# First feed-forward of a macaron layer: second product by Strassen's identity in tiles 1 to 7, with streamed first weights

### What does this kernel compute?

```python
def ffn(x, W_fc, W_proj):                 # (S, 1024), (4096, 1024), (1024, 4096)
    h = square(relu(x @ W_fc.T))
    y = h @ W_proj.T
    mem = zeros_like(y); count = 0        # five steps of a spiking neuron
    for _ in range(5):
        mem = 0.9 * mem + y - (mem > 1)
        count += (mem > 1)
    return count / 5

x = x + 0.5 * ffn(layernorm(x))
x = x + attention(layernorm(x))           # causal, 16 heads of 64, biases
x = x + 0.5 * ffn(layernorm(x))
```

### What does the change do?

In tiles 1 to 7 the first feed-forward's second product is done as seven products of half-size blocks, 32 matmuls each. VectorE makes the sums of blocks of h (`s5`, `s1`, `s2`, `s6`) and, once, of the weights (`weights`), and combines the products (`c12` to `c22`). The buffers of the sums of weights (`f1t`) lie where the first weights lay: these are written back during tiles 0 and 1 and streamed from tile 2 on, in 16 units of 512 KB a tile, through three buffers. x is loaded, updated and stored by quarters (256 tokens by 512 features). From tile 2 on there is one buffer of transposed tokens instead of two, one block of x to normalize from instead of two, and the normalized blocks of both norms share two buffers. ReLU goes to one buffer `r`, Square from there to h. The functions of the second feed-forward are shared with the first now, and with it its order of products and of quarters changed. The diff, cut to its core (`combine`, `counted`, `weights` are those of the second feed-forward before, `combine`, `spikes` and `weights`, with buffers as arguments):

```diff
+        f1ring = [sb(ph, f"f1ring{i}", [128, 2048], BF16) for i in range(3)]
+        f1l = sb(ph, "f1lnt", [128, 8 * TOK], BF16)
+        f1xa = sb(ph, "f1xa", [128, D], F32)
+        f1t = [[sb(ph, f"f1t{m}{i}", [128, 4096], BF16) for i in range(2)] for m in range(3)]
+        f1 = dict(ring=f1ring, lnt=f1l, t=f1t, slots=3,
                   wpr=[sb(ph, f"f1wpr{j}", [128, 4096], BF16) for j in range(8)],
-                  h=sb(ph, "f1h", [128, 32 * TOK], BF16),
...
+            f1["s"] = sb(tail, "f1s", [128, 12 * 256], BF16)
+            f1["y"] = [sb(tail, f"f1y{i}", [128, 1024], F32) for i in range(3)]
+            f1["r"] = sb(tail, "f1r", [128, 512], F32)
+            f1["xr"] = [sb(tail, f"f1xr{i}", [128, D], F32) for i in range(3)]
+            f1["xn"] = [sb(tail, f"f1xn{i}", [128, D], BF16) for i in range(2)]
+            f1["cnt"] = sb(tail, "f1cnt", [128, 1024], BF16)
+        with ExitStack() as tail:
...
+    QUARTER = ((0, 1), (0, 0), (1, 0), (1, 1))
+    MADE = 12 * (NT - 1)
...
+            pe.wait_ge(f["m_read"], read - 3)
+        pe.wait_ge(f["h_done"], 32 * i + 16)
+        for q in range(4):
+            if i == 1:
+                pe.wait_ge(f["t_made"], q + 1)
+            product(2, h4(t, 0, 0, q), t4(t, 0, q), q == 0, q == 3, f["m_psum"])
+        pe.wait_ge(f["h_relu"], 32 * i + 32)
+        for q in range(4):
+            pe.wait_ge(f["s_made"], made + q + 1)
+            product(1, s4(t, made + q), b4(t, 1, 1, q), q == 0, q == 3, f["s_used"])
...
+            pe.wait_ge(f["m_read"], read)
...
+            product(3, s4(t, made + 4 + q), t4(t, 1, q), q == 0, q == 3, f["s_used"])
...
+        pe.wait_ge(f["h_done"], 32 * i + 32)
...
+            product(0, h4(t, 1, 1, q), t4(t, 2, q), q == 0, q == 3, f["m_psum"])
+        pe.wait_ge(f["m_copy"], 2 * i - 1)
...
+            pe.wait_ge(f["s_placed"], placed + q + 1)
+            product(2, h4(t, 0, 1, q), b4(t, 1, 0, q), q == 0, q == 3, f["m_psum"])
+        pe.wait_ge(f["m_read"], read + 3)
+        for q in range(4):
+            pe.wait_ge(f["s_made"], made + 8 + q + 1)
+            product(1, s4(t, made + 8 + q), b4(t, 0, 0, q), q == 0, q == 3, f["s_used"])
+        pe.wait_ge(f["m_read"], read + 4)
+        for q in range(4):
+            if i == 1:
+                pe.wait_ge(f["t_made"], 16 + q + 1)
+            pe.wait_ge(f["s_placed"], placed + 4 + q + 1)
+            product(3, h4(t, 1, 0, q), b4(t, 0, 1, q), q == 0, q == 3, f["m_psum"])
+    def banks_free(pe, f, i, fk):
+        if i >= 2 and fk == 0:
+            pe.wait_ge(f["m_copy"], 2 * (i - 1))
+        if i >= 2 and fk == 2:
+            pe.wait_ge(f["m_read"], 8 * (i - 2) + 7)
...
+        def s5(self, i, q):
+            v, t, f = self.v, self.t, self.f
+            p = 12 * (i - 1) + q
+            if p >= t["slots"]:
+                v.wait_ge(f["s_used"], p - t["slots"] + 1)
+            v.wait_ge(f["h_done"], 32 * i + 20 + 4 * q)
+            v.tensor_tensor(s4(t, p), h4(t, 0, 0, q), h4(t, 0, 1, q), OP.add).then_inc(f["s_made"], 1)
+            v.wait_ge(f["s_made"], p + 1)
+            v.tensor_tensor(h4(t, 0, 1, q), h4(t, 0, 1, q), h4(t, 1, 1, q), OP.subtract).then_inc(f["s_placed"], 1)
+        def s1(self, i, q):
+            v, t, f = self.v, self.t, self.f
+            p = 12 * (i - 1) + 4 + q
+            v.wait_ge(f["s_used"], p - t["slots"] + 1)
+            v.tensor_tensor(s4(t, p), h4(t, 0, 0, q), h4(t, 1, 1, q), OP.add).then_inc(f["s_made"], 1)
+        def s2(self, i, q):
+            v, t, f = self.v, self.t, self.f
+            p = 12 * (i - 1) + 8 + q
+            v.wait_ge(f["s_used"], p - t["slots"] + 1)
+            v.tensor_tensor(s4(t, p), h4(t, 1, 0, q), h4(t, 1, 1, q), OP.add).then_inc(f["s_made"], 1)
+        def s6(self, i, q):
+            v, t, f = self.v, self.t, self.f
+            if q == 0:
+                v.wait_ge(f["s_made"], 12 * i)
+            v.tensor_tensor(h4(t, 1, 0, q), h4(t, 0, 0, q), h4(t, 1, 0, q), OP.subtract).then_inc(f["s_placed"], 1)
+        def c12(self, i):
+            v, f, (y0, y1, y2) = self.v, self.f, self.t["y"]
+            v.wait_ge(f["m_copy"], 2 * i - 1)
+            v.wait_ge(f["s_used"], 12 * (i - 1) + 4)
+            if self.x_new:
+                v.wait_ge(f["x_new"], self.x_new)
+            self.combine(8 * (i - 1) + 1, y0, y2, 1, OP.add)
+        def c22_m1(self, i):
+            v, f, (y0, y1, y2) = self.v, self.f, self.t["y"]
+            v.wait_ge(f["s_used"], 12 * (i - 1) + 8)
+            self.combine(8 * (i - 1) + 2, y2, y2, 3, OP.add)
+        def c11_m45(self, i):
+            v, f, (y0, y1, y2) = self.v, self.f, self.t["y"]
+            v.wait_ge(f["m_copy"], 2 * i)
+            self.combine(8 * (i - 1) + 3, y0, y1, 1, OP.subtract)
+            self.combine(8 * (i - 1) + 4, y0, y0, 3, OP.add)
+        def c11(self, i):
+            v, f, (y0, y1, y2) = self.v, self.f, self.t["y"]
+            v.wait_ge(f["m_psum"], 16 * (i - 1) + 12)
+            self.combine(8 * (i - 1) + 5, y0, y0, 2, OP.add)
+        def c21(self, i):
+            v, f, (y0, y1, y2) = self.v, self.f, self.t["y"]
+            v.wait_ge(f["s_used"], 12 * i)
+            self.combine(8 * (i - 1) + 6, y1, y1, 1, OP.add)
+            self.combine(8 * (i - 1) + 7, y2, y2, 1, OP.subtract)
+        def c22(self, i):
+            v, f, (y0, y1, y2) = self.v, self.f, self.t["y"]
+            v.wait_ge(f["m_psum"], 16 * i)
+            self.combine(8 * i, y2, y2, 3, OP.subtract)
...
+                elif i >= 2 and fk % 2 == 0:
+                    pe.wait_ge(f["ring_in"][u % 3], 16 * ((u - 32) // 3 + 1))
...
+                banks_free(pe, f, i, fk)
...
+                    w = w1(fk, dk) if i < 2 else f1ring[u % 3][:, unit_cols(0, fk, dk)]
...
+                if i == 1:
+                    pe.wait_ge(f["y_read"], 8)
+                g2_pe(pe, t, f, i)
...
+    def relu_square(a, f, t, n):
+        a.wait_ge(f["h_psum"], n + 1)
+        if n:
+            a.wait_ge(f["h_done"], n)
+        a.activation(t["r"][:], PB[n % 4], AF.Relu).then_inc(f["h_relu"], 1)
+        a.wait_ge(f["h_relu"], n + 1)
+        a.activation(t["h"][:, (n % 32) * TOK:(n % 32 + 1) * TOK], t["r"][:], AF.Square).then_inc(f["h_done"], 1)
...
+                relu_square(a, f, t, 32 * i + fk)
+                if i == 1 and fk in (6, 13, 21):
+                    for j in {6: (0, 1), 13: (2,), 21: (3,)}[fk]:
                         ln_rstd(a, 1, j)
+                if i > 1 and fk == 6:
+                    ln_rstd(a, 1, 4 * i - 4)
+                    ln_rstd(a, 1, 4 * i - 3)
+                if i > 1 and fk == 17:
+                    ln_rstd(a, 1, 4 * i - 2)
                     ln_rstd(a, 1, 4 * i - 1)
+                if 1 <= i < NT - 1 and fk == (26 if i == 1 else 19):
+                    ln_rstd(a, 0, 4 * (i + 1))
                 if i + 1 < TURNED and fk in (3, 6, 12, 18):
                     ln_rstd(a, 0, 4 * (i + 1) + fk // 6)
                 if i + 1 < TURNED and fk in (9, 15, 21, 27):
                     turn_copy(4 * (i + 1) + (fk - 9) // 6)
             if i:
+                if i + 1 < NT:
+                    ln_rstd(a, 0, 4 * i + 5)
+                copy3(a, t, f, i)
+                if i + 1 < NT:
+                    ln_rstd(a, 0, 4 * i + 6)
+                    ln_rstd(a, 0, 4 * i + 7)
+                copy4(a, t, f, i)
...
+                        v.wait_ge(f["h_psum"], 32 + 4 * (j + 1))
+                        v.wait_ge(wf_back[m], 32)
+                    sums.weights(m, q)
...
+                v.wait_ge(wp_back[m - 3], 64)
...
+        v.wait_ge(f["y_psum"], 6)
+        spikes0(5)
+        stats1(2)
+        weights(0)
+        v.wait_ge(f["y_psum"], 7)
+        spikes0(6)
+        apply1(1)
+        v.wait_ge(f["y_psum"], 8)
+        spikes0(7)
+        stats1(3)
+        apply1(2)
+        weights(1)
+        apply1(3)
+        stats0(8)
+        for i in range(1, NT):
+            more = i + 1 < NT
+            b = 4 * (i + 1)
+            if i > 1:
+                sums.c22(i - 1)
+                stats1(4 * i - 4)
+                stats1(4 * i - 3)
+                sums.quarter(i - 1, 2)
+                apply1(4 * i - 4)
+                apply1(4 * i - 3)
+                sums.quarter(i - 1, 3)
+                stats1(4 * i - 2)
+                stats1(4 * i - 1)
+                if more:
+                    stats0(b)
+                apply1(4 * i - 2)
+                apply1(4 * i - 1)
+                if more:
+                    apply0(b)
+            for q in range(3):
+                if i == 1 and q == 1:
+                    weights(2)
+                    apply0(b)
+                sums.s5(i, q)
+            if more:
+                stats0(b + 1)
+                apply0(b + 1)
+            if i == 1:
+                weights(3)
+            sums.s5(i, 3)
+            for q in (0, 1):
+                sums.s1(i, q)
+            if more:
+                stats0(b + 2)
+            sums.s1(i, 2)
+            sums.c12(i)
```

(221 more changed lines are left out.)

422 lines of the change are left out of this document (160 added, 262 removed).

### What does the profiler show before the change?

One profiled execution on the slowest core, in us unless ns is written; L12 is line 12 of the kernel. 1 busy time (PEld: TensorE's weight loads), 2 busy tenths in 40 slices (PEclk: granted clock), 3 DMA queues, 4 the chain that ended last, 5 costly groups with the idle time before them and its releaser, 6 DMA issues.

```text
span 2882.6 us, 40115 instructions; the slowest of 8 cores (2857.3 to 2882.6 us)
## 1 busy us (share of the span) xinstructions
PE 2741.5 (95%) x12832; PEld 1149.9 (40%) x12832; DVE 1312.3 (46%) x2043; ACT 1282.7 (44%) x1943; POOL 386.5 (13%) x511
## 2 busy tenths in 40 slices
PE   6999999999998979999998999999799999999997
PEld 3444444444443333333333333323344444444443
DVE  2165436436425245453436554422274355356346
ACT  4153252252340335567773557787223532532440
POOL 1000001001000033222123322222000000000000
PEclk9999999999999999999999999999999999999998
DMA  9733245354225454342245452512733532543440
GB/s 176 133 118 110 80 125 157 96 156 137 65 70 149 144 129 132 130 143 89 93 125 158 144 169 89 183 52 67 251 114 102 175 125 88 168 144 98 146 139 37
DMA packets 195847, 360.88 MB, mean 125 GB/s; under 512 B 110848, under 2 KB 110880, under 8 KB 188224
## 3 DMA queue, kind: packets, MB, share of 16 engines
q1 hardware_dynamic: 157072, 232.85, 26.5%
q0 software_dynamic: 38576, 125.48, 16.0%
HBM read 275.96 MB, written 92.54 MB: 128 GB/s over the span
## 4 chain that ended last, share of the span: by engine, by line
PE 79%; DMA 10%; DVE 4%; issue 3%; ACT 2%; POOL 1%; SPq 0%; DVEq 0%; ACTq 0%; POOLq 0%
PE pw L628 14%; PE pw L395 13%; PE pw L431 13%; PE pw L654 12%; PE pw L1037 8%; PE pw L946 6%; PE pw L1013 5%; PE pw L955 3%; PE pw L965 2%; DMA f1wfc<-wfc 2%; DMA aden<-au 2%; ACT ae L1103 2%; PE pw L645 2%; DMA f1wpr<-wpr 2%; DMA arb<-den 1%
## 5 line engine op out<-in xcount | busy, mean ns | idle before, releaser
L1103 ACT ACTIVATE ae<-pw,anegc 128x1024 bf16<-128x1024 f32 (+3 forms) x640 | 615.4, 989 | 345.8 <-PE pw L1013 238.4
L431 PE MATMUL pw<-f1lnt,f1wfc 128*128 128x512 bf16 x2048 | 448.8, 382 | 8.9 <-DMA f1wfc<-wfc 6.8
L628 PE MATMUL pw<-f3lnt,f3wfc 128*128 128x512 bf16 x2048 | 445.6, 380 | 8.1 <-ACT f3r L715 8.1
L395 PE MATMUL pw<-f1wpr,f1h 128*128 128x512 bf16 x2048 | 443.5, 379 | 0.7 <-DMA f1wpr<-wpr 0.7
L1037 PE MATMUL pw<-ae,av 128*65 128x512 bf16 (+3 forms) x1280 | 346.7, 361 | 9.1 <-DVE ae L1235 8.5
L715 ACT ACTIVATE f3r<-pw 128x512 f32<-128x512 f32 x256 | 152.9, 597 | 347.4 <-PE pw L628 347.0
L431 PEld LDWEIGHTS pw<-f1lnt,f1wfc 128*128 128x128 bf16 x2048 | 201.0, 98 | 253.6 <-issue 16.3
L628 PEld LDWEIGHTS pw<-f3lnt,f3wfc 128*128 128x128 bf16 x2048 | 200.8, 98 | 251.4 <-issue 11.2
L395 PEld LDWEIGHTS pw<-f1wpr,f1h 128*128 128x128 bf16 x2048 | 200.3, 98 | 242.6 <-issue 1.2
L946 PE MATMUL pw<-alnt,awqk 128*128 128x512 bf16 x1024 | 270.6, 387 | 23.5 <-DMA awqk<-wkb 12.3
L484 ACT ACTIVATE f1h<-pw 128x512 bf16<-128x512 f32 x256 | 152.9, 597 | 257.4 <-PE pw L431 252.9
(11 more groups left out here) (106 smaller groups left out, 2327.9 us busy)
## 6 DMA issues: line engine op xcount, KB each, us to landing
f3wfc<-wfcb SPq DMA_DIRECT2D x112, 512.0 KB, 4.0
x<-f1xr POOLq DMA_DIRECT2D x32, 512.0 KB, 3.0
awqk<-wqb SPq DMA_DIRECT2D x64, 256.0 KB, 2.6
awqk<-wkb SPq DMA_DIRECT2D x64, 256.0 KB, 2.8
awb<-wvb SPq DMA_DIRECT2D x16, 1024.0 KB, 5.7
awb<-wob SPq DMA_DIRECT2D x16, 1024.0 KB, 6.8
ax<-x SPq DMA_DIRECT2D x32, 512.0 KB, 4.2
arb<-den POOLq DMA_DIRECT2D x64, 256.0 KB, 3.9
```

What stands on the lines that cost most here:

```text
L395: x = pe.matmul(PB[bank], h[:, fk * TOK + j * 128:fk * TOK + (j + 1) * 128], wpr[fk // 4][:, (fk % 4) * 1024 + hf * 512:(fk % 4) * 1024 + ...
L431: x = pe.matmul(PB[fk % 4], wfc_of(t, fk, dk), lnt[:, dk * TOK:(dk + 1) * TOK], start=dk == 0, stop=dk == 7)
L628: x = pe.matmul(PB[fk % 4], w, t["lnt"][:, dk * TOK:(dk + 1) * TOK], start=dk == 0, stop=dk == 7)
L1103: a.activation(c3(ae[n % 4], 2)[:, :, u0:512], c3(PW[n % 2], 2)[:, :, u0:512], AF.Exp, bias=a_negc[w % 2][:, p:p + 1], scale=0.125).then_i ...
```

### How fast was the old version?

| | |
|---|---|
| device time, median of 3 runs | 2916.36 us (2913.22 to 3075.91) |
| profiled execution, its own time | 2884.76 us |
| its span, slowest core | 2882.6 us (cores 2857.3 to 2882.6) |
| TensorE busy | 2741.5 us, 95% |
| VectorE, ScalarE, GpSimd busy | 46%, 44%, 13% |
| mean granted clock of that core | 0.984 |
| first product of the first feed-forward, 2048 matmuls (L431) | 448.8 us |
| second product of the first feed-forward, 2048 matmuls (L395) | 443.5 us |
| first matmul of attention | 918.94 us from the start |

### What did the forecast say?

TensorE was taken to bound the first feed-forward from tile 1 on; 2916.4 - 48.4 + 3 + 2.4 + 8 + 5 = 2886 us, 8 times in 10 between 2864 and 2916.

### Did it help?

Slower: a run takes 1.1% more time than it did.

The changed kernel takes 2936.05 us (median of 7 runs) beside 2913.22 us before (median of 7, on the same chips); the ratio is 1.0106, 95% interval 1.0067 to 1.0145. It is slower by 1.1%, though TensorE has 224 matmuls less to do.

What follows compares the result with a forecast made beforehand.

Steps and rivals of the forecast that it cites:

- four costs: Whole kernel: 3 us at the start of attention, 2.4 us at the end, 8 us wait in tile 1, 5 us stalls.
- The saving: First feed-forward, tiles 1 to 7: 32 of 512 matmuls fewer a tile, 7 x (110.51 - 103.60) = 48.4 us less.
- the other three costs: Start of attention 3 us, later end of second feed-forward 2.4 us, wait in tile 1 8 us.
- the 5 us for stalls of the streamed weights near the casts: Tiles 2 to 5: unit loads have 6.9 us with three buffers, landed in 3.9 undisturbed; stalls near 10.0 us casts cost 5 us.
- VectorE's work: Tiles 1 to 7: combining blocks fits, with one to two microseconds of slack before the product waiting for bank 1's blocks.
- The wait in tile 1: Tile 1: x's fourth block loads behind the weights' write-back; ScalarE waits for its statistics, TensorE for ScalarE, 8 us.
- The end: End of the second feed-forward: it counts one quarter later, moving its end by 2.4 us, two passes of 1225 ns.
- the start of attention: After the last product, about 20 us of VectorE work remain, mostly hidden by the start of attention: 3 us cost.
- The rival: Streaming: all units land in 10.0 us, 4.48 us each instead of 3.45, some 99 us, 2985 us; over 2% slower 0.06.

### Why was the prediction wrong?

The forecast was 2886 us, 30 us less than before, in a range up to 2916. Measured were 2936 us and a ratio of 1.0106, 31 us more than before. The forecast added up a saving and four costs. The saving and the sum of the other three costs came out; the cost of streaming the first weights was 5 us in the forecast and some 64 us in the runs.

**The step that fails is the 5 us for stalls of the streamed weights near the casts.** The main cause of the outcome is the streaming of the first weights through three buffers beside the other transfers. With all streamed loads and TensorE's waits for them left out (it then multiplies by the units left in the buffers, with as many matmuls), the kernel was 64 us faster than the changed one, ratio to before 0.9887 instead of 1.0106. Without its 5 us the forecast would have been 2881 us, a ratio of 0.988: all but this term was right in sum. Of the 64 us, 42 are due to when the casts of attention's weights (transfers that turn them into bfloat16) are issued. The same casts issued during the second products gave 0.9963 (0.9932 to 0.9994), which turns the loss of 1.1% into a gain of 0.4%. Both differences are uncertain by some 15 us. The other 20 us or so belong to the stream beside the loads and stores of x, which alone still made TensorE wait 14 to 23 us a core. The step had two errors:

- *The transfers were counted one by one.* I set 10.0 us, the landing of a cast in the kernel before, beside a unit's 3.9 us and the 6.9 us that three buffers leave it (a unit is 512 KB of the first weights), and added 5 us for all collisions, without working them out. But GpSimd's queue waits for VectorE twice in every first product and then lets out four to seven transfers within 5 us, while TensorE uses up a unit every 3.45 us. With no cast among them the slowest unit took 7.2 to 9.2 us in the mean, with one cast 11.2, with two 15.4 and up to 19.0. TensorE waited 0.6 us behind the second group of a tile without a cast and 4.8 with one, 2.6 behind the first without and 6.8 with two. The order of that queue, and what stands behind each of its waits, could be read from the diff. I read it only for tile 1.
- *There was no term for the clock.* The waits themselves were 41 to 65 us a core. In and behind each longer one the granted clock stood at 0.50 for 3 to 10 us, and the matmuls that ran at it made tiles 2 to 7 another 18 to 22 us longer. In the kernel before, and without streaming, the clock was 1.00 from 250 us to attention.

**The saving was right.** The forecast was 48.4 us, 6.91 us in each of seven tiles. Without streaming a tile takes 103.61 us with no idle time, against 110.51 before. On core 4, at full clock in tile 0 before and after, attention began 51.3 us later (968.6 for 917.3 us). With 48.4 us saved, 99.7 us had to be lost: 57.4 are waits for units, 17.1 waits for ScalarE (12.8) and VectorE (4.3), nearly all in tile 1, and 21.1 slow matmuls in tiles 2 to 7. About 4 us are left, which nothing here separates; the clock was below 1.00 for a time behind the wait in tile 1 too.

**VectorE's work was right.** The combining of the block products was expected to fit into the tiles. It does: in tiles 2 to 7 TensorE never waits for VectorE.

**The wait in tile 1 was right in kind, and half again as large.** I had priced the load of the fourth block of x, behind the write-back in GpSimd's queue, at 8 us. VectorE waited 17.8 us for that load on core 4, ScalarE for VectorE, and TensorE 12.1 us for ScalarE; on core 5 it was 12.6. On cores whose clock was at 0.81 until 205 us the wait was hidden. With that load put ahead of the write-back the wait vanished, but 5 to 7 us returned as a wait for VectorE on the cores with full clock, and those at 0.81 had nothing to gain; the ratio was 1.012 (1.0061 to 1.0178). That the rest of the sum came out nearly right is in part luck: this wait was larger than its price where it fell, and on the other cores absent.

**The end was nearly right.** After the last matmul, where the forecast had 2.4 us for a quarter counted later, 21.2 us became 24.4. For the start of attention it had 3 us, which no run isolates. From the first matmul of attention to the end the cores took 1951.7 us in the mean in one execution of the kernel before, 1957.5 in another, and 1959.9 in the changed kernel, so what is left is less than two executions of the same kernel differ by.

**The rival had the mechanism but not the size.** The slower case written beside the forecast let every unit land in 10.0 us and gave 2985 us; it set these 99 us on top of the 5 instead of in their place, so 2980 was meant. The median landing was 5.7 us on the slowest core, and only units near a group of other transfers were late: 27 to 36 of 96 took over 7 us. The outcome lay between the two. The forecast gave within 2% of before, where it fell, a chance of 0.88; but its range ended at the time before and left no room for a kernel that is slower by 1%.

### What carries over to other kernels?

Where a load is to be streamed through few buffers, write down its slack (here 6.9 us) and look for the worst group of transfers that other queues can let out at once, not for the median landing of each. A queue that waits for a computing engine saves up everything behind that wait, so large transfers that nobody needs soon belong where the streamed buffers rest; here even one 512 KB cast in a group of four others added 4 us of waiting. Add to each wait of TensorE the slow matmuls behind it: on core 4, 57 us of waiting came with 21 us of slow matmuls.

### What did the runs show of the hardware?

- **A granted clock of 0.81, by pairs of cores.** From about 43 to 205 us some cores were granted 0.81, between the two levels of 0.50 and 1.00. It took cores 4 and 5 in the second trace of the kernel before, cores 2 and 3 in the one without streaming and in the one with the fourth block of x loaded early, cores 4 to 7 in the one with the casts moved, cores 0 to 3 with 6 and 7 in the changed kernel's, and none in the first trace of the kernel before. In the kernel before a core that had it began attention 21 to 28 us later than one that had not. The Trainium skill ("TensorE: Matmul & The Clock Gate", "Seeing it yourself") describes a peak-current limiter that grants 13/16 of the clock to a whole die once three of its cores run dense matmuls. The level agrees, 13/16 being 0.8125; but here it also took two cores of a die and left the other two at 1.00, and in these kernels it ended near 205 us although the matmuls went on.
- **Which trace one happens to have.** One execution of the kernel before had such a pair and one had not, and their spans were 2906.1 and 2882.6 us. This 0.8% is nearly as much as the whole effect of the change.
- **DMA in a group.** In a group of thirteen transfers of 256 and 512 KB issued within 15 us, most slowed down: units from 3.8 to 14.6 us, casts from 10.0 to 16.5, stores of x to 17.0 where they took 3.8 in the kernel before (311 to 863 us).
